# The loads behind the last attention step issued without waiting for counts of scores

## The chip, the cores and the metric

The kernel runs on the 8 cores of one Trainium2 chip. Every core does the same program on its own 1024 of the 8192 tokens; nothing is sent between cores. The metric is the device time of the slowest core in microseconds (us), as the median of several executions.

## The reference, cut to what matters

One layer: attention with a sliding window and rotary positions, a residual and a layer norm; then a linear layer with a routed low-rank addition, a residual and a second layer norm. Sizes: hidden 4096, 32 query heads, 8 key/value heads, head size 128, window 1024, x of 2 x 4096 x 4096 in float32.

```python
q, k, v = x @ wq, x @ wk, x @ wv            # rope on q and k
allowed = (j <= i) & (j > i - 1024)
attn = softmax(where(allowed, q @ k.T * 128 ** -0.5, min))
x = layernorm(x + (attn @ v) @ wo)
out = x @ W.T + b + (x @ A[:r].T) @ B[:, :r].T    # r picked per token by a gate
x = layernorm(x + out)
```

## The kernel before, in words

All five engines have a program written out by hand (`tensor_program` and so on) and meet by semaphores. Stages on TensorE (PE), in order: the opening and `quad` (projections for the 1024 tokens ahead of the window, then the first own ones), 256 attention steps u, the output projection (`wo_mm`, L435) in 8 blocks of 512 columns, and the linear layer (L494), also in 8 blocks.

**An attention step** u does one head on 128 queries. PE makes 128 x 1152 scores (L390 to L393), DVE masks them and takes the row limit (`mask_max`), ACT takes exp into one of four softmax buffers (`pbuf`, L567), DVE divides by the row sum (`p_scale`, L645), and SP transposes the tile by DMA (L890). A pair p of steps is then multiplied with V by nine matmuls on PE (`av`, L411), in step 2p + 7. PE runs its instructions in the order written, so between the scores of two steps it gets `filler` matmuls (L356, the projections of later heads; up to step 237) and, from step 240 on, `wo_partial` (L372): the first 28 of 32 products of output block 0, for tiles 0 to 5, ten or eleven matmuls a step. Tiles 6 and 7 are made behind step 255 (L437), between the last three `av`.

The waits that tie steps together are these: scores(u) wait for exp(u-2); exp(u) waits for the transpose of tile u-4, whose buffer it takes; `av(p)` waits for both transposes of its pair; the transpose of u waits for `p_scale(u)`.

**The loads** are all issued by GpSimd (POOL), in the order of `gpsimd_program`. They read float32 from HBM and write bf16, 1024 KB a load on the SBUF side. Behind the slices for the fillers come four chunks of output weights for block 0 (L776 by `chunk_load`, L832; each waits for a filler slot to come free, the last for the last filler), then the six loads of this case: `res_load(0)`, a residual block of x for the columns of block 0; four chunks of block 1's weights (L843), put into the half of the x buffer that the fillers have left; and `res_load(1)`. The residual loads (L835) come in rows of 512 numbers, the chunks in rows of 2048. Ahead of each stands a wait for a count of scores (`s_sc`): 242 for the first, 245, 248, 251 and 254 for the chunks, 256 for the last. Behind them the next loads wait for the last `av` (`s_av`, L848). Block 1's products (L437 with `wchunk(1, ...)`) are the first to use the four chunks.

Of the kernel before, what the change touches and what calls it, by code (L numbers as in the profile page):

```python
# [24 lines left out]
NU = 256  # L25
# [102 lines left out]
def build_program():  # L128
# [21 lines left out]
    with contextlib.ExitStack() as es:  # L150
# [103 lines left out]
        def sem(name):  # L254
            return E(nc.semaphore(name))
# [14 lines left out]
        s_sc, s_m0, s_m1, s_m2 = sem("scores"), sem("edge_masked"), sem("halo_masked"), sem("row_min")  # L270
# [487 lines left out]
        def gpsimd_program(g_):  # L758
# [75 lines left out]
            def res_load(ob):  # L834
                g_.dma_start(out=XB[:, :].rearrange("p (t c) -> p t c", c=D)[:, :, ob * 512:(ob + 1) * 512],  # L835
                             in_=xo[:, ob * 512:(ob + 1) * 512].rearrange("(t p) c -> p t c", p=128),
                             max_dma_last_dim=8192).then_inc(s_res[ob], 16)

            g_.wait_ge(s_sc, 242)
            res_load(0)  # L840
            for c in range(4):
                g_.wait_ge(s_sc, 245 + 3 * c)
                g_.dma_start(out=XB[:, c * 8192:(c + 1) * 8192].rearrange("p (t c) -> p t c", c=D)[:, :, 2048:4096],  # L843
                             in_=wo_r[1][:, c * SLOT:(c + 1) * SLOT].rearrange("p (t c) -> p t c", c=2048),
                             max_dma_last_dim=8192).then_inc(s_w1x[c], 16)
            g_.wait_ge(s_sc, NU)
            res_load(1)
            g_.wait_ge(s_av, NP)  # L848
            for c in range(4):
# [73 lines left out]
        @block.gpsimd  # L923
        def _(g_):
            gpsimd_program(g_)
# [95 lines left out]
```

## Time and profile before

| | us |
|---|---|
| median of 3 runs | 2138.1 |
| lowest, highest | 2136.88, 2335.14 |
| profiled execution, whole time | 2137.59 |
| its span on the slowest core (core 0) | 2135.8 |
| spans of the eight cores | 2110.5 to 2135.8 |
| PE busy | 2064.9 (97%) |
| DVE busy | 997.5 (47%) |
| ACT busy | 587.2 (27%) |
| DMA queue q0 (loads), share of 16 engines | 46.4% |
| DMA queue q1 (transposes, stores), share of 16 engines | 26.8% |

Times count from the first instruction of the span. The profile shows one execution on the slowest core. PE is the busy engine; an idle time counts only where PE waits. POOL and SP do no arithmetic here: they issue transfers, and what matters of them is when a transfer is issued and when it lands. The share of a DMA queue is the time of its packets over 16 engines, and since packets of the two queues can overlap on an engine, the shares of a stretch can add up to more than 100%.

### The profile page before, as it was taken

To read this page: it belongs to the slowest core of one execution; us is meant where nothing else is said; L and a number is where in the kernel's file an instruction comes from. 1 tells how busy PE (TensorE), PEld (TensorE's weight loads), DVE (VectorE), ACT (ScalarE), POOL (GpSimd) and SP (SyncE) were. 2 spreads that over 40 slices of the span, in tenths; PEclk is the share of its full clock that TensorE was granted. 3 is DMA by queue.
4 is the path that set the end of the run, shared out by engine and by line. 5 is a ranking of instruction groups with operands and counts; after the bars stand their busy time and mean duration, and the time that the engine had idled before them with its cause. 6 is when DMAs were issued, how large, how long until landed. Compare 5 with 4: busy or idle time off the path is not lost.

```text
span 2135.8 us, 31087 instructions; the slowest of 8 cores (2110.5 to 2135.8 us)
## 1 busy us (share of the span) xinstructions
PE 2064.9 (97%) x10688; PEld 1007.6 (47%) x10688; DVE 997.5 (47%) x2418; ACT 587.2 (27%) x1000; POOL 117.7 (6%) x177
## 2 busy tenths in 40 slices
PE   6999999999999999999997989999999999999997
PEld 2444444555555555555553444444444444444443
DVE  0040027888888878787878732211225121111124
ACT  0050035555555656555555400000000000000003
POOL 4000000000000000000000010000000000000000
PEclk9999999999999999999999999999999999999999
DMA  9993958888878888888887999356649544444417
GB/s 151 169 171 57 165 106 139 139 134 142 145 142 138 134 147 143 148 134 140 140 148 124 171 126 163 54 94 94 93 73 188 100 81 79 79 79 79 68 32 295
DMA packets 398746, 267.19 MB, mean 125 GB/s; under 512 B 349568, under 2 KB 357888, under 8 KB 396544
## 3 DMA queue, kind: packets, MB, share of 16 engines
q0 software_dynamic: 49744, 162.11, 46.4%
q1 hardware_dynamic: 348848, 103.10, 26.8%
q8 instruction: 88, 1.44, 0.3%
q14 instruction: 66, 0.54, 0.1%
HBM read 324.24 MB, written 16.78 MB: 160 GB/s over the span
## 4 chain that ended last, share of the span: by engine, by line
PE 85%; DMA 6%; SPq 3%; DVE 3%; issue 2%; ACT 1%; POOL 0%; DVEq 0%; ACTq 0%; POOLq 0%
PE PS L356 25%; PE PS L494 19%; PE PS L437 18%; PE PS L287 6%; PE PS L411 5%; PE PS L338 5%; DMA R<-R 4%; PE PS L390 2%; DMA R<-wquad 2%; SPq L894 2%; PE PS L391 2%; SPq L890 1%; DVE PS L630 1%; ACT R L567 1%; PE PS L476 1%
## 5 line engine op out<-in xcount | busy, mean ns | idle before, releaser
L356 PE MATMUL PS<-XB,R 128*128 128x512 bf16 x2816 | 665.4, 379 | 0.7 <-ACT R L538 0.7
L494 PE MATMUL PS<-R,KV 128*128 128x512 bf16 x2048 | 463.4, 381 | 1.5 <-DVE XB L708 1.5
L356 PEld LDWEIGHTS PS<-XB,R 128*128 128x128 bf16 x2816 | 265.7, 98 | 254.3 <-issue 2.0
L567 ACT ACTIVATE R<-PS,nmax 128x1152 bf16<-128x1152 f32 x256 | 312.0, 1219 | 243.1 <-DVE rcp L643 194.8
L437 PE MATMUL PS<-R,KV 128*128 128x512 bf16 x1624 | 352.3, 380 | 0.0
L494 PEld LDWEIGHTS PS<-R,KV 128*128 128x128 bf16 x2048 | 201.3, 98 | 246.3 <-issue 7.5
L437 PEld LDWEIGHTS PS<-R,KV 128*128 128x128 bf16 x1624 | 159.3, 98 | 192.1 <-issue 1.8
L635 DVE TENSOR_SCALAR_CACHE_REDUCE PS<-PS,nmid 128x256 f32<-128x256 f32 (+6 forms) x224 | 199.9, 892 | 43.1 <-DVE PS L630 43.1
L287 PE MATMUL PS<-XB,R 128*128 128x512 bf16 x768 | 170.3, 384 | 21.3 <-DMA R<-wquad 21.3
L739 DVE TENSOR_TENSOR XB<-PS,XB 128x512 bf16<-128x512 f32 x64 | 44.2, 690 | 295.6 <-PE PS L476 295.6
L708 DVE TENSOR_TENSOR XB<-PS,XB 128x512 bf16<-128x512 f32 x58 | 40.1, 691 | 276.0 <-PE PS L437 276.0
L411 PE MATMUL PS<-R,KV 128*128 128x256 bf16 x1152 | 149.5, 276 | 19.6 <-ACT R L567 15.2
L630 DVE TENSOR_SCALAR_CACHE_REDUCE PS<-PS,c_halo 128x896 f32<-128x896 f32 (+6 forms) x224 | 167.8, 749 | 0.0
L645 DVE TENSOR_SCALAR R<-R,rcp 128x1152 bf16<-128x1152 bf16 x256 | 135.1, 528 | 29.2
L627 DVE TENSOR_TENSOR PS<-PS,c_edge 128x256 f32<-128x256 f32 x256 | 109.9, 429 | 78.9 <-ACT R L567 48.8
L411 PEld LDWEIGHTS PS<-R,KV 128*128 128x128 bf16 x1152 | 111.9, 99 | 66.3 <-issue 32.9
L581 ACT ACTIVATE rstd<-rstd 128x1 f32<-128x1 f32 x16 | 3.2, 203 | 501.6 <-DVE rstd L688 501.6
L287 PEld LDWEIGHTS PS<-XB,R 128*128 128x128 bf16 x768 | 75.2, 99 | 115.7 <-issue 29.2
L338 PE MATMUL PS<-R,XB 128*128 128x512 bf16 x512 | 110.7, 379 | 0.0
L612 DVE TENSOR_TENSOR R<-R 128x512 bf16<-128x512 bf16 x80 | 33.5, 419 | 164.6 <-ACT R L538 164.1
L390 PE MATMUL PS<-KV,R 128*128 128x512 bf16 x256 | 97.2, 380 | 7.6 <-ACT KV L543 5.3
L543 ACT ACTIVATE KV<-PS 128x256 bf16<-128x256 f32 x128 | 49.0, 383 | 185.2 <-PE PS L411 184.7
(78 smaller groups left out, 1369.5 us busy)
## 6 DMA issues: line engine op xcount, KB each, us to landing
R<-wsl POOLq DMA_DIRECT2D x44, 1024.0 KB, 8.9
R<-w_r POOLq DMA_DIRECT2D x32, 1024.0 KB, 16.9
R<-wo_r POOLq DMA_DIRECT2D x28, 1024.0 KB, 18.4
R<-wquad POOLq DMA_DIRECT2D x16, 1024.0 KB, 31.8
y<-R SPq DMA_DIRECT2D x16, 1024.0 KB, 5.1
XB<-xt POOLq DMA_DIRECT2D x16, 512.0 KB, 41.2
XB<-xt POOLq DMA_DIRECT2D x4, 2048.0 KB, 25.1
XB<-xo POOLq DMA_DIRECT2D x8, 1024.0 KB, 30.3
```

What stands on the lines that cost most here:

```text
L287: mm = t.matmul(bank(b), wblk(blk, kc, sl * 128, 128), XB[:, kc * 1024 + half * 512:kc * 1024 + half * 512 + 512], start=(kc == first), st ...
L338: mm = t.matmul(bank(b), XB[:, kc * 1024 + b * 128:kc * 1024 + b * 128 + 128], wblk(blk, kc, 0, 512), start=(kc == 0), stop=(kc == DC - 1))
L356: mm = t.matmul(bank(6 + n % 2), slot_w(i, kc), XB[:, kc * 1024 + half * 512:kc * 1024 + half * 512 + 512], start=(kc == 0), stop=(kc == D ...
L390: t.matmul(PS[:, b0:b0 + 512], q, ktile(g, (sg + 1) * 128, 512), start=True, stop=True)
L411: mm = t.matmul(bank(2, 256, 128), vtile(g, tile), pt[:, i, :], start=(i == 0), stop=(i == 8))
L437: mm = t.matmul(bank(tt), dview[:, kc, tt * 128:(tt + 1) * 128], wchunk(ob, kc), start=(kc == first), stop=(kc == last))
L494: mm = t.matmul(bank(m % 6), zst, wchunk(ob + 8, kc), start=(kc == 0), stop=False)
L567: a.activation(pbuf(u), PS[:, sbuf0(u):sbuf0(u) + KW], AF.Exp, bias=nmax[:, u % 2:u % 2 + 1], scale=-1.0, accum_out=sums[:, u % 2:u % 2 + ...
L627: v.tensor_add(edge, edge, c_edge[:, :]).then_inc(s_m0, 1)
L630: v.tensor_scalar(halo, halo, c_halo[:, :], HUGE, ALU.add, ALU.min, accum_out=nmid[:, u % 2:u % 2 + 1]).then_inc(s_m1, 1)
L635: v.tensor_scalar(own, own, 0.0, nmid[:, u % 2:u % 2 + 1] if sg < 7 else HUGE, ALU.add, ALU.min, accum_out=nmax[:, u % 2:u % 2 + 1]).then_ ...
L645: v.tensor_scalar_mul(pbuf(u), pbuf(u), rcp[:, u % 2:u % 2 + 1]).then_inc(s_pn, 1)
```

## The change

The three lines (six waits, as one stands in a loop of four) that hold back the six loads are taken out; the loads themselves, their order, their targets and their semaphores stay.

```diff
-            g_.wait_ge(s_sc, 242)
             res_load(0)
             for c in range(4):
-                g_.wait_ge(s_sc, 245 + 3 * c)
                 g_.dma_start(out=XB[:, c * 8192:(c + 1) * 8192].rearrange("p (t c) -> p t c", c=D)[:, :, 2048:4096],
                              in_=wo_r[1][:, c * SLOT:(c + 1) * SLOT].rearrange("p (t c) -> p t c", c=2048),
                              max_dma_last_dim=8192).then_inc(s_w1x[c], 16)
-            g_.wait_ge(s_sc, NU)
             res_load(1)
             g_.wait_ge(s_av, NP)
```

POOL's instructions around the place, as a piece of the difference between the two programs (L776 are weight chunks, L835 the residual loads, L843 and L841 the four chunks of block 1; "scores" is `s_sc`, "job_done" the fillers, "av_done" is `s_av`):

```order
 L776 DMA R<-wo_r 128x2x2048 [waits job_done] x4
-L835 DMA XB<-xo 128x8x512 [waits scores]
-L843 DMA XB<-wo_r 128x2x2048 [waits scores] x4
-L835 DMA XB<-xo 128x8x512 [waits scores]
+L835 DMA XB<-xo 128x8x512
+L841 DMA XB<-wo_r 128x2x2048 x4
+L835 DMA XB<-xo 128x8x512
 L776 DMA R<-wo_r 128x2x2048 [waits av_done]
 L776 DMA R<-wo_r 128x2x2048 x3
```

Nothing changes its place: the six loads lose their waits and so stand directly behind the last chunk of block 0, and the wait for the last `av` stays behind them. The other engines' instructions and their order are the same in both programs, apart from line numbers.

## Rows read from the trace of the kernel before

**Rows 1.** The page's head, its PE busy time, and exp among the costliest groups

```profile
span 2135.8 us, 31087 instructions; the slowest of 8 cores (2110.5 to 2135.8 us)
...
PE 2064.9 (97%) x10688; PEld 1007.6 (47%) x10688; DVE 997.5 (47%) x2418; ACT 587.2 (27%) x1000; POOL 117.7 (6%) x177
...
L567 ACT ACTIVATE R<-PS,nmax 128x1152 bf16<-128x1152 f32 x256 | 312.0, 1219 | 243.1 <-DVE rcp L643 194.8
```

**Rows 2.** Busy time by stretch: from:to, length, each engine (instructions), PE clock, DMA

```profile
1174.00:1222.00 48.00, 46.23 (x267) 24.28 (x265) 36.06 (x97) 21.66 (x39) 3.67 (x5) 1.00 1.08 175
1222.00:1250.20 28.20, 21.50 (x104) 10.79 (x102) 3.39 (x11) 4.26 (x8) 0.88 (x1) 0.88 1.05 106
```

**Rows 3.** Chain of waits from 1216 to 1246: start, length, what

```profile
1228.80 14.41 DMA R<-R
```

**Rows 4.** PE in order of time, core 0: start, length, line [wait, who ended it]

```profile
1166.21 2.08 PE L411 MATMUL PS<-R,KV 128*128 128x256 bf16 x9 [2.61 <-ACT R L567]
...
1176.61 0.38 PE L390 MATMUL PS<-KV,R 128*128 128x512 bf16 x1
...
1220.96 0.38 PE L390 MATMUL PS<-KV,R 128*128 128x512 bf16 x1
...
1243.56 2.08 PE L411 MATMUL PS<-R,KV 128*128 128x256 bf16 x9 [4.39 <-DMA R<-R]
...
1248.98 1.15 PE L411 MATMUL PS<-R,KV 128*128 128x256 bf16 x9
```

**Rows 5.** PE in order of time on core 4: last scores and last attention group

```profile
1220.17 0.38 PE L390 MATMUL PS<-KV,R 128*128 128x512 bf16 x1
...
1238.10 1.15 PE L411 MATMUL PS<-R,KV 128*128 128x256 bf16 x9
```

**Rows 6.** Softmax transposes: landing (median) 1140 to 1156; issue times (ns) 1161.5 to 1245

```profile
R<-R SPq DMA_TRANSPOSE x5, 3.2
...
L890 SPq DMA_TRANSPOSE R<-R x20: 1272/3696/6607, 1161.9 to 1241.1; - x20
```

**Rows 7.** DMA queues in 1163:1167 (two), 1170:1172, 1648:1672, 1178:1182, 1236:1240: packets, MB, share

```profile
q0 software_dynamic: 169, 0.69, 103.7%
q1 hardware_dynamic: 49, 0.01, 2.0%
...
q1 hardware_dynamic: 1939, 0.48, 122.1%
...
q1 hardware_dynamic: 879, 0.22, 6.9%
...
q1 hardware_dynamic: 149, 0.04, 19.0%
...
q1 hardware_dynamic: 729, 0.18, 47.5%
```

**Rows 8.** The paced chunks' line: duration (ns), first and last start; issue to landing

```profile
L843 POOL DMA_DIRECT2D XB<-wo_r x4: 696/702/710, 1184.6 to 1215.3; - x4
...
DMA to landing us min/median/max: 8.4/10.4/11.5
```

**Rows 9.** Eight z transposes (L894), then four w_r chunks (L776), each with its landing

```profile
L894 SPq DMA_TRANSPOSE KV<-XB x8: 4866/4908/30098, 1606.1 to 1676.1; - x8
...
DMA to landing us min/median/max: 6.8/8.0/32.3
...
L776 POOL DMA_DIRECT2D R<-w_r x4: 696/702/882, 1643.4 to 1648.6; - x4
...
DMA to landing us min/median/max: 12.2/19.9/26.7
```

**Rows 10.** The chunk issued at 1159.4 (KB, landing); two residual loads and their landing

```profile
R<-wo_r POOLq DMA_DIRECT2D x1, 1024.0 KB, 10.3
...
L835 POOL DMA_DIRECT2D XB<-xo x2: 873/877/881, 1267.2 to 1268.0; - x2
...
DMA to landing us min/median/max: 55.4/59.1/62.7
```

## The prediction

> **What bounds the kernel now.** I read the page first. TensorE (PE) is busy for 2064.9 of 2135.8 us on the slowest core [rows 1], so over the whole span only about 71 us are not matmul, and the change can bring back no more than what is idle around it. The six waits that go away stand in one place: the end of attention, where the fillers (the projection matmuls that PE runs between two attention steps) have run out and partial products of the first output block take their place. Next I read the busy times of that stretch [rows 2]. From 1174 to 1222 PE is busy for 46.2 of 48.0 us, so this part is bound by PE and the pacing costs it next to nothing. From 1222 to 1250 PE is busy for 21.5 of 28.2 us: 6.7 us are idle, and the granted clock has fallen to 0.88.
>
> The chain of waits says what that tail waits for [rows 3]: not for the loads but for the transposes of the softmax tiles on SP's queue. The last one on the chain lands 14.4 us after its issue. The matmuls show it too [rows 4]: one of the last attention-times-V groups waits 4.39 us for a transpose. On core 4 the same tail, from the last scores at 1220.17 to the last such group at 1238.10, takes 17.9 us [rows 5]; on core 0 it goes from 1220.96 to 1248.98, 28.0 us. So a gain of about 10 us is there to be had, if the last transposes met no load.
>
> **What a transpose costs, alone and beside a load.** A softmax tile is 128 x 1152 in bf16, 0.295 MB. With no load under way a transpose lands 3.2 us after its issue; in the last stretch, beside loads, the issue alone of 20 of them takes 1.3 to 6.6 us, 3.7 in the median [rows 6]. The DMA queues show why [rows 7]; q0 is the loads, q1 the transposes. From 1163 to 1167 a chunk of weights flows, a transpose is pending (the first of the 20, of 1161.9), and q1 has 2.0% of the engines against 103.7% for q0. From 1170 to 1172, with no load flowing, q1 moves 0.48 MB in 2 us: 240 GB/s, 1.2 us a tile. So while weights flow the transposes stand nearly still, and they catch up between loads. The scores of steps 242 to 255 start every 3.41 us, from 1176.61 to 1220.96 [rows 4], which asks for 0.295 MB in 3.41 us, 87 GB/s, on average. The kernel before gets this because its loads come one at a time: the four paced chunks are issued from 1184.6 to 1215.3, one in 10.2 us, and land after 8.4 to 11.5 us [rows 8].
>
> **What the change does.** It takes six waits from POOL (one before the first residual load, four before the chunks, one before the second residual load) and adds none. No instruction is added, removed or moved on PE, DVE, ACT or SP, and POOL's order stays. The six loads are queued directly behind the last chunk of block 0, issued at 1159.4; POOL needs 0.7 us for a chunk [rows 8]. What stands behind them on POOL still waits for the last attention group, as before, so nothing later is issued earlier, and the six are not late for block 1. Removing the waits themselves is worth nothing, since POOL is not waited for.
>
> What it does cost is worked out in three steps. **(1) How long the loads flow.** Loads without pacing are seen once beside a transpose: four chunks are issued from 1643.4 to 1648.6, the first lands 12.2 us after its issue, the last 26.7 after [rows 9]. From 1655.6 to 1675.3 that is 6.57 us each. Two residual loads issued at 1267.2 and 1268.0, behind a queue, land 55.4 and 62.7 us later [rows 10], 8.1 us apart. The last chunk of block 0, issued at 1159.4, lands at 1169.7 [rows 10]; then 4 x 6.57 + 2 x 8.1 = 42.5 us follow without a gap, until 1212.2, or 1.2 us later for each tile that gets through.
>
> **(2) How many tiles get through.** In the chunk flow q1 moves 0.01 MB in 4 us (2.5 GB/s), and beside the four chunks issued together 0.22 MB in 24 us (9 GB/s) [rows 7]. This last stretch is the nearest thing to the changed kernel that the trace has: one of eight larger transposes takes 30.1 us to issue and 32.3 to land there, where their medians are 4.9 and 8.0 [rows 9]. In a residual load (pieces of 512 numbers) q1 moves 0.04 to 0.18 MB in 4 us, 10 to 45 GB/s [rows 7]. Over 26.3 us of chunks and 16.2 us of residual this makes 0.07 to 0.24 and 0.16 to 0.73 MB, so 0.8 to 3.3 tiles. I take 2, the middle: the deep queue speaks for the upper end in the chunks, and the two residual rows are far apart.
>
> **(3) What PE can do meanwhile.** There are four softmax buffers, so exp of step u waits until tile u-4 is transposed, and scores of step u+2 wait for that exp. Counted back from the last of the 20 transposes [rows 6], the one issued at 1161.9 is tile 236. As long as 236 has not landed, exp(240) and scores(242) stand, so PE stops after the work of step 241, just before 1176.61 [rows 4]. With n tiles through, the loads end at 1212.2 + 1.2n, the next tile lands 1.2 us later, its exp takes 1.2 [rows 1], and scores(242+n) start. From there 13-n steps of 3.41 us follow, then the undisturbed tail of 17.9 us, and 1 us for the clock: behind a wait of 2.61 us at 1166.2 nine matmuls took 2.08 us [rows 4], where core 4's took 1.15 [rows 5]. With n = 2 the loads end at 1214.6, scores resume at 1217.0, the last scores start 11 x 3.41 us later at 1254.5, and the last attention group at 1254.5 + 17.9 + 1 = 1273.4. It was 1248.98: a loss of 24 us, the better tail counted in. With n = 0.8 it is 27, with n = 3.3 21.5: each tile more saves 3.41 - 1.2 = 2.2 us.
>
> **Sum.** What follows is issued relative to this point and keeps its length, so the profiled time of 2137.6 us becomes 2162 us. That execution stands 0.5 us under the median of 2138.1. Core 0 should stay the slowest or nearly so: a core with a good tail already, as core 4, loses some 10 us more, but the cores' spans reach from 2110.5 to 2135.8 us [rows 1].
>
> **The rivals.** *Turn and turn about.* If the DMA engines gave the transposes a fair part of a deep queue, attention would go on at its pace, the loads would still be over before the tail, and the 10 us of the tail would come back: 2137.6 - 10 = 2128 us. It needs q1 at 87 GB/s while loads flow; loss and gain are level where n is 13, since 24 / 2.2 = 11 tiles above 2, which is 3.8 MB in 58 us, 66 GB/s. The rows show 2.5 to 45 [rows 7]; against the chunks' rows I give it 0.08. The Trainium skill has a rule of this sort: in "DMA: Bandwidth & Descriptors", section "Queues, rings and completion order", each DMA engine goes round the queues that have work and drains one packet of each in turn. By that rule a pending transpose would not stand still, and it speaks for this rival; the trace agrees for the residual loads at best in part, and not for the chunks, where 2.0% stands beside 103.7%.
>
> *Part of the way.* The trickle might be as in the last residual load throughout, 45 GB/s: a tile in 6.6 us, n = 7.6 in 50 us of loads, a loss of 24 - 5.6 x 2.2 = 12 us, so 2150 us. For it speaks that two of the six loads are residual ones, against it the four chunks of 1643.4 [rows 9]. 0.14.
>
> *No change at all,* about 2138: the loads would have to be held by something else, such as room in POOL's ring. Against it stand the residual loads that were issued 0.8 us apart and landed 55 and 63 us later, with a long queue ahead of them [rows 10]. 0.03.
>
> *Much slower.* The six loads could each take as long as the slowest paced chunk, 11.5 us [rows 8], and starve the tiles all that time: 69 us of loads instead of 42, a loss of 24 + 27 = 51 us, so 2189 us; from 62 us of loads on it is over 2%. But an 11.5 counts the start and the transposes that moved meanwhile. 0.05.
>
> **How the numbers follow.** My own case has 0.70, with 2155 to 2170 as its range (n from 0 to 4, with and without the clock's 1 us). The range of 2143 to 2172 takes in the part-of-the-way case and leaves out turn and turn about, no change and much slower, together 0.16, and some edges. Two per cent is 43 us, about what a measurement of this kernel tells from no change: only "much slower" reaches it, and no case gains that much. So faster 0.01, same 0.94, slower 0.05.
>
> **What would show it.** In the changed profile POOL's six loads stand within 6 us of the last chunk and land in one run, the last near 1212 to 1217. In that run q1 has under 10% during chunks, and a transpose takes over 20 us to land. PE stands idle for some 30 us between 1175 and 1215, with its clock down at the end, and the tail behind the last scores takes about 18 us without a wait for a transpose. It would be wrong if q1 keeps a share of a quarter or more while chunks flow, if scores go on at 3.4 us, or if the tail still waits for DMA.

## The result and the profile after

The changed kernel takes 2157.9 us in the median (2153.2 to 2160.0, 5 runs), the kernel before 2143.8 beside it; the ratio is 1.0085 with a 95% interval of 1.0063 to 1.0106, so about 18 us slower, and not over the 2% at which the prediction drew its line. Some executions are disturbed and take up to 2540 us (two of the five of the kernel before): the medians count them, the ratios and their intervals leave them out, and of one control below too few others are left for a ratio.

| | before | after |
|---|---|---|
| median | 2138.1 (first 3 runs), 2143.8 (5 runs) | 2157.9 |
| profiled execution, whole time | 2137.59 | 2153.22 |
| its span, slowest core | 2135.8 (core 0) | 2151.7 (core 7) |
| spans of the eight cores | 2110.5 to 2135.8 | 2136.4 to 2151.7 |
| PE busy | 2064.9 | 2064.0 |

PE does the same work in the same time; all that came is idle time. From the page after: the head, PE's busy time (to be held against [rows 1]), and the scores' line, with 23.9 us of idle time ahead of it, 18.6 of it for exp; before it was 7.6 us in all, on core 0.

```profile
span 2151.7 us, 31081 instructions; the slowest of 8 cores (2136.4 to 2151.7 us)
PE 2064.0 (96%) x10688; PEld 1007.3 (47%) x10688; DVE 998.4 (46%) x2418; ACT 588.3 (27%) x1000; POOL 117.7 (5%) x177
...
L390 PE MATMUL PS<-KV,R 128*128 128x512 bf16 x256 | 97.9, 382 | 23.9 <-ACT R L567 18.6
```

POOL's six loads in the profile after: chunks (L841) and residual loads (L835), each with durations in ns, first and last start, and the times from issue to landing.

```profile
L841 POOL DMA_DIRECT2D XB<-wo_r x4: 716/733/750, 1167.1 to 1169.1; - x4
DMA to landing us min/median/max: 23.2/31.4/38.4
...
L835 POOL DMA_DIRECT2D XB<-xo x2: 903/914/926, 1166.2 to 1169.8; - x2
DMA to landing us min/median/max: 17.2/30.8/44.4
```

All six are issued within 3.7 us, right behind the last chunk of block 0 (issued at 1165.5 on this core, landed 10.7 us later at 1176.1), and land one after another, the first at 1183.4 and the last at 1214.3. Before, the chunks alone were issued over 31 us [rows 8].

Busy time by stretch on the slowest core after (columns as in [rows 2]):

```profile
1175.00:1180.00 5.00, 5.00 (x19) 2.17 (x20) 2.71 (x8) 1.05 (x2) 0.00 (x0) 0.66 1.17 180
1180.00:1210.00 30.00, 8.90 (x34) 3.93 (x32) 4.89 (x12) 3.01 (x5) 0.00 (x0) 0.70 1.13 184
1210.00:1257.00 47.00, 43.52 (x230) 22.07 (x231) 31.30 (x84) 19.85 (x35) 0.00 (x0) 0.90 0.56 104
1257.00:1275.70 18.70, 18.70 (x108) 10.21 (x106) 3.94 (x12) 4.16 (x8) 0.00 (x0) 1.00 0.25 49
```

From 1180 to 1210 PE works 8.9 of 30 us, at a granted clock of 0.70, while the DMA engines are full; the tail behind 1257 is without a gap. PE in order of time on that core, to be held against [rows 4]: scores of steps 240, 242, 243, 244 and 255 (L390), two waiting attention groups (L411), and the last one.

```profile
1174.99 0.59 PE L390 MATMUL PS<-KV,R 128*128 128x512 bf16 x1 [0.63 <-ACT KV L543]
...
1186.39 2.08 PE L411 MATMUL PS<-R,KV 128*128 128x256 bf16 x9 [5.14 <-ACT R L567]
...
1190.40 0.63 PE L390 MATMUL PS<-KV,R 128*128 128x512 bf16 x1
...
1210.05 0.58 PE L390 MATMUL PS<-KV,R 128*128 128x512 bf16 x1 [16.01 <-ACT R L567]
...
1216.23 2.08 PE L411 MATMUL PS<-R,KV 128*128 128x256 bf16 x9 [2.51 <-ACT R L567]
...
1219.82 0.38 PE L390 MATMUL PS<-KV,R 128*128 128x512 bf16 x1
...
1256.67 0.38 PE L390 MATMUL PS<-KV,R 128*128 128x512 bf16 x1
...
1274.60 1.15 PE L411 MATMUL PS<-R,KV 128*128 128x256 bf16 x9
```

Step 243 waits 16.0 us for exp(241), and exp waits for the tiles. Tile 237, whose buffer exp(241) takes, is issued at 1172.09, needs 9.3 us for the issue alone and lands 36.4 us after it began; the longest before was 18.0 us. Tile 238, which holds exp(242), follows at 1181.55 and takes 33 us. The chain of waits after has their issues, and the last line gives the times from issue to landing of the four transposes between 1168 and 1206:

```profile
1168.18 3.77 SPq L887
...
1172.09 9.31 SPq L887
...
1181.55 33.09 DMA R<-R
...
DMA to landing us min/median/max: 10.2/24.9/36.4
```

And the DMA queues after, in three stretches: 1170 to 1172 (block 0's last chunk, which began to flow at 1168.1), 1198 to 1206 (block 1's chunks), 1208 to 1212 (the second residual load); q0 the loads, q1 the transposes: packets, MB, share.

```profile
q0 software_dynamic: 83, 0.34, 104.1%
q1 hardware_dynamic: 7, 0.00, 0.5%
...
q0 software_dynamic: 393, 1.54, 96.4%
q1 hardware_dynamic: 390, 0.10, 9.6%
...
q0 software_dynamic: 611, 0.63, 91.7%
q1 hardware_dynamic: 612, 0.16, 29.6%
```

Here is what I had not read before the change: where both queues have work all the time, the numbers of packets are the same, 393 and 390, 611 and 612. Counted in the order of their starts, neither queue is ever more than nine packets ahead of the other in these two stretches. The engines do take turns, one packet of each. But a packet of a chunk has 4096 bytes (1.54 MB in 377 of the 393; the other 16 have 4), one of a residual load 1024, and one of a transpose 256. The trace of the kernel before had it already. While its second chunk of block 1 flowed, from 1198 to 1202:

```profile
q0 software_dynamic: 174, 0.71, 97.6%
q1 hardware_dynamic: 174, 0.04, 9.1%
```

### The profile page after: what moved, and what is told of

The parts are those of the page before. It is cut to its first block, busy times and chain, and to the rows that moved or that the text cites. A ratio compares the mean times of both kernels' runs of the same rounds, so it can differ in the third digit from the quotient of the medians.

```text
span 2151.7 us, 31081 instructions; the slowest of 8 cores (2136.4 to 2151.7 us)
## 1 busy us (share of the span) xinstructions
PE 2064.0 (96%) x10688; PEld 1007.3 (47%) x10688; DVE 998.4 (46%) x2418; ACT 588.3 (27%) x1000; POOL 117.7 (5%) x177
## 4 chain that ended last, share of the span: by engine, by line
PE 81%; DMA 7%; DVE 4%; issue 3%; SPq 2%; ACT 2%; POOL 0%; DVEq 0%; ACTq 0%; POOLq 0%
PE PS L356 22%; PE PS L494 19%; PE PS L437 18%; PE PS L287 6%; DMA R<-R 6%; PE PS L338 5%; PE PS L411 5%; DMA R<-wquad 2%; PE PS L390 2%; SPq L891 2%; PE PS L391 1%; DVE PS L630 1%; ACT R L567 1%; DVE PS L627 1%; PE PS L476 1%
## 5 line engine op out<-in xcount | busy, mean ns | idle before, releaser
L411 PE MATMUL PS<-R,KV 128*128 128x256 bf16 x1152 | 150.3, 277 | 23.7 <-ACT R L567 23.7
L411 PEld LDWEIGHTS PS<-R,KV 128*128 128x128 bf16 x1152 | 112.1, 99 | 71.6 <-issue 37.9
L390 PE MATMUL PS<-KV,R 128*128 128x512 bf16 x256 | 97.9, 382 | 23.9 <-ACT R L567 18.6
```

What stands on the lines that cost most here:

```text
L390: t.matmul(PS[:, b0:b0 + 512], q, ktile(g, (sg + 1) * 128, 512), start=True, stop=True)
L411: mm = t.matmul(bank(2, 256, 128), vtile(g, tile), pt[:, i, :], start=(i == 0), stop=(i == 8))
```

## The experiments

For all kernels I read one more number from the profile (one execution of each) on each core: the **stretch** from the start of the scores of step 240 to the end of the last attention group. On core 7 after, it is 1274.60 + 1.15 - 1174.99 = 100.8 us. **Tiles through** are the transposes from tile 236 on, 20 in all, that land before the last of the six loads does; where the second residual load stands behind the last attention group, they are 20 by the order alone.

| kernel | median us, all runs | ratio to before (95%) | stretch: mean of the cores (least, most) | tiles through |
|---|---|---|---|---|
| before | 2141 to 2144 | 1 | 77.6 (72.9, 86.9) | 17 |
| after | 2157.9 | 1.0085 (1.0063, 1.0106) | 101.5 (100.2, 103.8) | 2 |
| pieces of 2048 (control) | 2158 and 2164 (two runs) | - | 102.5 (100.7, 104.3) | 2 |
| pieces of 512 | 2154.9 | 1.0047 (1.0013, 1.0080) | 95.6 (93.2, 97.4) | 5 |
| pieces of 256 | 2150.0 | 1.0039 (1.0014, 1.0064) | 92.3 (90.6, 94.6) | 8 |
| tiny loads | 2129.7 | 0.9935 (0.9910, 0.9961) | 70.6 (70.1, 71.0) | - |
| first wait back | 2154.8 | 1.0056 (1.0033, 1.0078) | 99.6 (98.1, 101.3) | 5 to 6 |
| last wait out only | 2142.6 | 1.0003 (0.9976, 1.0029) | 78.1 (73.8, 88.0) | 15 to 16 |
| residual load behind | 2141.4 | 0.9985 (0.9959, 1.0012) | 78.9 (74.5, 93.0) | 20 |
| the same, pieces of 256 | 2134.0 | 0.9954 (0.9930, 0.9978) | 73.7 (71.3, 75.8) | 20 |
| pieces of 256 only, all waits kept | 2137.6 | 0.9978 (0.9959, 0.9998) | 76.1 (74.0, 77.6) | 17 to 18 |
| both, and block 0's last chunk in 256 | 2136.2 | 0.9968 (0.9951, 0.9986) | 74.5 (71.0, 77.5) | 20 |

My theory at this point: the transposes get one packet in turn with each packet of a load, so it is the size of the load's pieces, and not the queue as such, that starves them (**turns**). The rival is the prediction's own reading: while a load flows the transposes stand still, and they move in the gaps alone (**gaps**).

**The size of the pieces.** Each of the four chunks is loaded in two halves, in pieces of 2048, 512 or 256 numbers; PE waits for both halves. The diff shows the new lines of the run with 512 and leaves out the old load that they replace; the other two have 8192 and 1024 for 2048 in the fourth line (bytes of float32).

```diff
+                for t in range(2):
+                    g_.dma_start(out=XB[:, c * 8192 + t * D + 2048:c * 8192 + t * D + 4096],
+                                 in_=wo_r[1][:, c * SLOT + t * 2048:c * SLOT + (t + 1) * 2048],
+                                 max_dma_last_dim=2048).then_inc(s_w1x[c], 16)
...
-                t.wait_ge(s_w1x[c], 16)
+                t.wait_ge(s_w1x[c], 32)
```

> The changed kernel with each of block 1's four chunks loaded as two halves of one row block each, still in pieces of 2048 numbers (4096 bytes written). A control for the next two runs. Theory of turns: while a load flows, each DMA engine takes one piece of the load and one 256-byte piece of a transpose in turn, so the transposes' share is set by the size of the load's pieces. It expects the same as the changed kernel, 2155 to 2161 us. Theory of gaps: transposes move only between loads, whatever the pieces; the same number.

> The same halves in pieces of 512 numbers (1024 bytes written), as the residual loads have them. Turns: one 256-byte piece for each 1024 bytes, so the transpose queue moves 36 to 40 GB/s during the chunks instead of about 11, five to six tiles get through instead of two, and the time falls to about 2145 us (2141 to 2150). Gaps: the transposes stand as before, and as a chunk in such pieces flows for 7.2 us instead of 6.05, the time rises to about 2162 us.

> The same halves in pieces of 256 numbers (512 bytes written). Turns: one 256-byte piece for each 512 bytes, 50 to 60 GB/s for the transposes during the chunks and about nine tiles through; about 2143 us (2137 to 2150), the chunks taking 9 to 10 us each. Gaps: no more tiles than before and chunks of 7 to 10 us, so 2162 to 2172 us.

The DMA queues while block 1's chunks flow, pieces of 2048 (1192 to 1202):

```profile
q0 software_dynamic: 430, 1.56, 96.5%
q1 hardware_dynamic: 431, 0.11, 8.7%
```

pieces of 512 (1190 to 1205):

```profile
q0 software_dynamic: 2313, 2.30, 91.9%
q1 hardware_dynamic: 2310, 0.58, 29.8%
```

pieces of 256 (1192 to 1212):

```profile
q1 hardware_dynamic: 4876, 1.21, 46.5%
q0 software_dynamic: 4869, 2.46, 88.7%
```

Turns holds to the packet: 430 and 431, 2313 and 2310, 4869 and 4876, and again neither queue gets more than nine packets ahead. In GB/s the transposes get 11, 39 and 60, and 2, 5 and 8 tiles pass. The same bytes are loaded in the same order with no gap (the loads' queue pauses for 0.3 us at most), and the stretch shrinks from 102.5 to 95.6 to 92.3 us. Gaps is out: it had no more tiles pass and the time rise. What parts the two is the stretch, whose ranges over the cores do not meet (93.2 to 97.4 and 90.6 to 94.6 against 100.2 to 104.3), and the tiles; the ratios alone would not, as their intervals overlap that of the changed kernel. The times I expected (2145 and 2143 us) were too low, though; the stretch fell by 7 and 10 us, and not by 13 to 15. Three and six more tiles at the prediction's 2.2 us each are 6.6 and 13; I had set the new sum, with its too early restart, against the measured time of the changed kernel. With 256 another thing came in. POOL, not held by any semaphore, issued the last halves late:

```profile
1163.86 5.26 POOL L842 DMA_DIRECT2D XB<-wo_r  x6
1182.05 0.89 POOL L842 DMA_DIRECT2D XB<-wo_r  x1 [12.93 <-issue]
1191.60 0.87 POOL L842 DMA_DIRECT2D XB<-wo_r  x1 [8.66 <-issue]
```

So something does hold POOL once enough small pieces are queued, as one of the prediction's rivals supposed for the change itself, where it did not occur.

**The loads' traffic taken away.** The six loads of the changed kernel are cut to 64 columns (`res_tiny` is a residual load of 64 columns and 128 rows), so that block 1 is made from old data.

```diff
-            res_load(0)
+            res_tiny(0)
...
-                g_.dma_start(out=XB[:, c * 8192:(c + 1) * 8192].rearrange("p (t c) -> p t c", c=D)[:, :, 2048:4096],
+                g_.dma_start(out=XB[:, c * 8192 + 2048:c * 8192 + 2112],
+                             in_=wo_r[1][:, c * SLOT:c * SLOT + 64],
...
-            res_load(1)
+            res_tiny(1)
```

> The changed kernel with the six loads cut to 64 columns each, so that block 1 works on old data: the load traffic of the stretch is left out, the order of issue and every semaphore stay. Both theories (the loads' traffic starves the transposes): scores of steps 240 to 255 every 3.4 us, no wait of the matmuls for a transpose, from the scores of step 240 to the end of the last attention group about 70 us instead of 100, so about 2127 us (2122 to 2132). If the loss came from something else than the traffic of the six loads, the time would stay near 2155 us.

PE in order of time: scores of steps 242 and 255, the last attention group.

```profile
1182.29 0.38 PE L390 MATMUL PS<-KV,R 128*128 128x512 bf16 x1
...
1225.97 0.38 PE L390 MATMUL PS<-KV,R 128*128 128x512 bf16 x1
...
1243.90 1.15 PE L411 MATMUL PS<-R,KV 128*128 128x256 bf16 x9
```

13 steps in 43.7 us, 3.36 each, a tail of 17.9 us, and 70.1 to 71.0 us for the stretch on the eight cores. The whole loss comes from the traffic of the six loads, 30.9 us of it in the changed kernel. The kernel before pays 7.0 for the same traffic.

**Some of the waits.** First the changed kernel with its first wait put back, then the kernel before with only its last wait out.

```diff
+            g_.wait_ge(s_sc, 242)
             res_load(0)
```

> The changed kernel with the first of the six waits put back (count 242 ahead of the first residual load), the other five left out. Theory of turns (no gap, few tiles through): the tiles up to 239 pass before the six loads flow, the loads then flow without a gap for about 38 us and let two or three more tiles through; the stretch from the scores of step 240 to the end of the last attention group takes about 94 us (101.5 in the changed kernel, 77.6 before, means over the cores), so about 2151 us. Rival: the loss comes from the one collision with the last chunk of block 0, which holds tile 236; then this wait alone brings back nearly all, about 79 us for the stretch and 2142 us.

```diff
-            g_.wait_ge(s_sc, NU)
             res_load(1)
```

> The kernel before with only the last wait (count 256) left out, so that the second residual load stands directly behind the fourth chunk. Turns: one gap of some 4 us is lost and the last load ends some 5 us earlier in the tail, which nearly cancel: the stretch takes 75 to 80 us, 2137 to 2144 us. Rival: any wait taken out costs its part of the loss, a sixth of the 24 us, so 82 us or more.

With the first wait back, POOL on the slowest core issues the six at 1181 to 1185, and as many tiles pass as I had said (5 to 6). Yet the stretch falls by 2 us only, to 99.6. The rival, which had all come back, is out; but my 94 was wrong too. Against the same steps the six are issued some 13 us later than in the changed kernel, and they flow longer: on core 0 for 43.3 us, from their first packet at 1180.9 to the last landing at 1224.2, where I had 38. So the loads end some 10 us later (50.5 us behind the scores of step 240 on core 0, not 40.4), and most of the four tiles more, worth 3.41 us each, is spent on that. So it is not one collision that costs, but the whole run of loads in large pieces without a gap. With only the last wait out the stretch is 78.1 against 77.6 and the ratio 1.0003: a gap before the last load shows no worth by itself, as expected; the mean does not reach the rival's 82 us, though two single cores do (83.3 and 88.0).

**A better order.** The second residual load goes behind the wait for the last attention group.

```diff
-            g_.wait_ge(s_sc, NU)
-            res_load(1)
             g_.wait_ge(s_av, NP)
+            res_load(1)
```

> The kernel before with the second residual load moved behind the wait for the last attention group, first in line there, so that the last transposes meet one load fewer. Turns: the wait for the last tiles mostly goes, the tail takes 19 to 21 us on all cores (19 to 29 before), the stretch about 74 us, so 2136 to 2140 us where the kernel before has 2140 to 2144. Rival: block 1 then waits for that load (it lands 8 to 10 us after its issue, and block 1's first tile is ready some 16 us after), or for the four chunks behind it; no gain, or a loss of 5 us.

The tail, from the last scores to the end of the last attention group, fell to 19 to 21 us on all cores (29.2 on core 0 before), but the mean stretch did not: 78.9, with 93.0 on core 7 and 76.8 over the other seven. The ratio is 0.9985, not to be told from 1. On core 7 two chunks took 16.9 and 25.4 us, with both queues slow. DMA of that core from 1208 to 1220:

```profile
DMA packets 954, 0.69 MB, mean 58 GB/s; under 512 B 839, under 2 KB 839, under 8 KB 953
...
q1 hardware_dynamic: 830, 0.21, 93.1%
q0 software_dynamic: 123, 0.47, 48.6%
```

0.69 MB in 12 us with the engines busy: each packet takes several times as long. What slows them I have not found. Other profiles of paced kernels have it too. With only the last wait out it is on the core with a stretch of 88.0 (22 to 26 GB/s from 1192 to 1200). In the kernel before it is on core 0 itself, in the very tail from which the prediction took its 10 us, from 1228 to 1232:

```profile
DMA packets 574, 0.20 MB, mean 50 GB/s; under 512 B 502, under 2 KB 574, under 8 KB 574
...
q1 hardware_dynamic: 502, 0.13, 125.0%
q0 software_dynamic: 72, 0.07, 27.5%
```

The same kernel with block 1's chunks as halves in pieces of 256, still paced, and then this second edit alone (the diffs are those above):

> The same, with block 1's four chunks as halves in pieces of 256 numbers, still paced. Turns: a chunk then flows for 9 us instead of 6, but half of its bytes again go to the transposes, so the little waits of PE between steps 242 and 255 and in the tail go too: the stretch takes 71 to 73 us, 1 to 3 us less than with the residual load moved alone. Rival (gaps): longer chunks leave shorter gaps at the same pacing, so the stretch takes 78 us or more.

> The kernel before, all six waits kept, with block 1's four chunks as halves in pieces of 256 numbers; the second residual load stays where it was. It parts the two edits of the run that had both. Turns: the small waits between steps 242 and 255 go, the residual load still meets the last tiles (a quarter of its bytes go to them), so the stretch from the scores of step 240 to the end of the last attention group takes 74 to 76 us (77.6 before, 73.7 with both), about 2136 to 2140 us. Rival: only the residual load's place counts; 77 to 79 us, 2141 us.

Both edits together give 73.7 us, a little over the 71 to 73 I expected, and a ratio of 0.9954 (0.9930 to 0.9978), 7 to 10 us under before: this version beats both kernels. The rival, by which longer chunks leave too short gaps, is out. The pieces alone give 76.1 us and 0.9978 (0.9959 to 0.9998). The two intervals overlap, so what the moved load adds to the pieces is not shown. Waits between 1165 and 1250 with both edits (who, for whom: us in total, times, longest):

```profile
ACT R L567 <- DMA R<-R: 9.8, 3, 4.7
...
PE PS L411 <- ACT R L567: 6.7, 6, 2.6
```

No group waits for a transpose itself any more (4.39 us in [rows 4]).

Last, block 0's final chunk in pieces of 256 as well.

```diff
-                chunk_load(0, c, wo_r[0])
+                chunk_load(0, c, wo_r[0], 1024 if c == 3 else 8192)
```

> The run with both edits, and the last chunk of block 0, which meets tiles 236 and 237, also in pieces of 256 numbers. Turns: tile 236 lands some 6 us after its issue instead of 8.8, so the wait of 2.6 us and the half-speed matmuls behind it, just ahead of the scores of step 240, shrink; from the last filler on 2 to 3 us less, so 2131 to 2134 us. Rival: the first matmuls on block 0's last chunk then wait for it, as it lands 3 us later; no gain, 2134 us or more.

The wait that was to shrink is there unchanged:

```profile
1178.45 2.08 PE L411 MATMUL PS<-R,KV 128*128 128x256 bf16 x9 [2.61 <-ACT R L567]
```

The chunk lands after 12.1 us instead of 10.3, the ratio is 0.9968 (0.9951 to 0.9986), and nothing is won. Turns missed here: tile 236 lands 9.2 to 9.9 us after its issue on the eight cores, not 6, as its own packets begin only 4.3 us after the issue. But the 2.6 us ahead of step 240 are not a wait for a tile either. The chain of waits goes from the scores of step 238 over DVE and exp to that group:

```profile
1173.98 0.38 PE PS L390
...
1174.81 0.44 DVE PS L627
...
1176.99 1.32 ACT R L567 x2
...
1178.45 2.09 PE PS L411 x9
```

Steps 238 and 239 have no filler to cover it; whether one would help I did not try.

## Why the prediction was right, and where it was not

The sum gave 2162 us and the measurement 2157.9, inside my own case (2155 to 2170) and with the sign that I forecast. The mechanism held: the six loads flow in one run, the tiles stand, PE waits. That the number came so near owes something to misses that offset each other. Point by point:

- **What bounds the place.** Right about the wait, too large in its size. With no load beside it the tail has no wait, in the changed kernel and with the tiny loads alike (17.9 us to the start of the last group, as on core 4 in [rows 5]). But the load alone is not what made core 0's tail 10 us longer: on core 3 the same load was issued in the tail, at 1234.8, landed 11.0 us later, and the tail took 19.1 us to the end of the last group, with no wait. On core 0 the load fell into a stretch in which both queues were slow (50 GB/s, above) and took 20.0 us. In the mean of the cores the better tail is worth 3.3 us (22.4 before, 19.1 after).
- **How long the loads flow.** Too long by 4 to 7 us. From 1176.1 to 1214.3 they took 38.2 us with two tiles through; I had 42.5 and 2.4 more for the tiles. The chunks landed 6.05 us apart (1183.4 to 1207.6), and the residual loads took 7.2 and 6.7, not 6.57 and 8.1. My rows were taken beside other traffic; whether that is the reason I did not try.
- **How many tiles get through.** Two landed, as taken, but that was in part luck. q1 moved 0.94 MB from 1176.1 to 1214.3, the bytes of 3.2 tiles and the upper end of my 0.8 to 3.3, and the third tile landed 0.3 us behind the last load. The rates were 12 GB/s in chunks (0.10 MB in 8 us), above my 9, and 40 in the residual, near my 45; a shorter flow made up for part of it.
- **How PE goes on.** PE stopped and went on as told, but it was idle for 22.4 us from 1175 to 1215, not some 30, and scores(244) began 5.5 us after the last load (1219.82 behind 1214.3), not 2.4. I had scores(244) follow their exp at once. In PE's order the rest of step 243 comes first, an attention group that waits for the same exp and five products: 3.6 us from 1216.23, at a granted clock of 0.56. My 1 us for the clock was too little for that. From there 11 steps took 36.9 us (37.5) and the tail 17.9 (17.9).
- **The loss in the stretch.** 24 us predicted for core 0, 20.7 measured there (81.2 to 101.9). The mean over the cores is 23.9, near my 24 by chance, as the mean has a smaller gain in the tail.
- **"What follows is issued relative to this point and keeps its length", and core 0 staying the slowest.** The first held in the mean: behind the last attention group the cores took 879.0 us before and 877.4 after. The second failed. Core 0 was the slowest before because its tail (29.2 us) and what follows it (885.7 us, where the others had 875.2 to 880.0) were the longest of the eight. After, the tail is 19.1 us on every core, and what follows took core 0 878.3 us; 5.5 of these 7.4 us went between the first and the last product of the linear layer, and why I have not traced. So the mean of the cores' spans rose by 21.0 us (2124.0 to 2144.9), but the slowest core's by 15.9 only, and the time by about 18 us, not 24.
- **The rule of the Trainium skill.** I wrote that the trace agrees with it "not for the chunks, where 2.0% stands beside 103.7%". That was a misreading. The Trainium skill says in "DMA: Bandwidth & Descriptors", section "Queues, rings and completion order", that an engine goes round its queues and drains a packet of each; the runs agree with it to the packet (393 and 390, 2313 and 2310, 4869 and 4876). In these runs the packet of a turn is one of the profile's packets, of 256 to 4096 bytes. What made the rival fail is that the turns are unequal, 4096 bytes against 256. I had taken turns to mean that tiles would keep their pace, and had read from the shares that they stand still. With the sizes put in, the turns give the share itself: 1.54 MB in 8 us are 193 GB/s, and 193 x 256 / 4096 = 12 GB/s, as measured. The 2.0% belongs to the start of a transpose: from 1162 to 1165.7 q1 has only 32 packets of 4 bytes, and the transpose's own packets begin 3.8 us after its issue of 1161.9, where with no load it is 1.2 (1153.3 after 1152.1). Why they begin late beside a chunk I have not found; the changed kernel has the same in the like place (7 packets against 83).
- **The rivals.** Turn and turn about needed 66 to 87 GB/s, which even pieces of 256 did not give (60). Part of the way is what smaller pieces give (5 and 8 tiles through); with the loads as they are it did not occur. No change is out, as all six loads were issued within 3.7 us, and so is much slower, as a chunk took 6.05 us and not 11.5. The change did what it says.

## What to carry to other kernels

Two DMA queues that compete on an engine share it by packets and not by bytes (393 and 390 here): a small-piece transfer that something waits for loses to a large-piece load in the ratio of their piece sizes. If a latency-bound transfer must live beside bulk loads, leave gaps between the loads, as the waits here did, and cut the loads beside it into smaller pieces (256 numbers here; beside transposes the load then takes some 27% longer, 2.46 MB in 20 us against 1.56 in 10). Taking out waits that pace the loads looks free, since the waiting engine is not on the critical path, but it is the transfers beside them that pay.

## What the runs showed of the hardware that I had not expected

- The equal packet counts of two busy queues, within 1% in six stretches, whatever the packets' sizes.
- POOL held for 12.9 and 8.7 us without a semaphore, once loads in pieces of 512 bytes were queued behind each other.
- A transpose whose own packets begin 3.8 us after its issue when a chunk has just begun to flow, where it is 1.2 us with no load.
- Stretches of some 8 to 20 us on single cores in which all packets of both queues are slow (22 to 58 GB/s together with busy engines, where 170 to 205 is usual). In the profile with only the residual load moved, the core that had one was the slowest by 11.8 us (2143.4 against 2131.6). Their cause is open.
